# Order of the setup transfers and of the last down-weight load in a token, attention and expert kernel

## The diff under test

The scalar engine's queue waits for the token rows before it issues the 1 MB of output weights, and issues the attention weights behind its three stack copies. The sync engine's queue issues the five loads of the later layer's weights behind its stack copies and behind the first two chunks of expert weights. VectorE makes its bf16 constants ahead of the row sum and not behind the split. ScalarE waits for the scaled norm weights at the first chunk of expert weights, and no longer ahead of the first group's SiLU. The matmuls that fill TensorE's waits go from 10, 20 and 6 to 8, 30 and 8. In the last steps of the attention stage the load of the eighth down weights is issued ahead of `free_h2` of clip 14, and ScalarE's part of it stands behind the last clip's context copy (`c_copy_cx`), one step later than before.

```diff
-WARM = 10, 20, 6
+WARM = 8, 30, 8
@@ sync engine, setup
-            sp.dma_start(Wqkv[:, :, 0:D], ...).then_inc(s["ld_ffn"], 16)   # and 4 more: Wk, Wv, Wo, Wr
 
             sp.wait_ge(s["split_rows"], 1)
             for n, part in ((0, sp_h), (1, sp_m), (2, sp_l)):
                 sp.dma_start(Wst[ROWS * n:ROWS * (n + 1), :], part).then_inc(s["stacked"], 16)
...
             for n in range(NE * DC):
+                if n == 2:
+                    sp.dma_start(Wqkv[:, :, 0:D], ...).then_inc(s["ld_ffn"], 16)   # and 4 more
                 if n >= 2:
                     sp.wait_ge(s["w_split"], n - 1)
@@ sync engine, end of the attention stage
             load_down(6)
+            load_down(7)
             free_h2(LAST - 1)
-            load_down(7)
             keep_h2(LAST)
@@ scalar engine, setup
             def w_first_part(i, k):
                 n = 2 * i + k
+                if n == 0:
+                    act.wait_ge(s["setup_l2"], 1)
                 act.wait_ge(s[f"ld_wgu{k}"], i * 32 + 32)
...
+            act.wait_ge(s["ld_tok"], 16 * 7)
             act.dma_start(WoT[:], ...).then_inc(s["ld_wo"], 16)
-            for w, a in enumerate((aWq, aWk, aWv)):
-                act.dma_start(rawW[:, w], ...).then_inc(s["ld_attn"], 16)
             act.wait_ge(s["split_rows"], 1)
             for n, part in ((3, sp_h), (4, sp_m), (5, sp_h)):
                 act.dma_start(Wst[ROWS * n:ROWS * (n + 1), :], part).then_inc(s["stacked"], 16)
+            for w, a in enumerate((aWq, aWk, aWv)):
+                act.dma_start(rawW[:, w], ...).then_inc(s["ld_attn"], 16)
             act.wait_ge(s["ld_wo"], 16)
             A(flat(WoH), flat(WoT), ACT.Copy, scale=WS).then_inc(s["setup_wo_high"], 1)
             tok_copy_x(0, 0)
-            act.wait_ge(s["setup_l2"], 1)
             tok_silu(0, 0)
@@ scalar engine, step of the attention stage
                 c_copy_cx(k0)
+                d_first_part(k0, 7)
...
                 z_copy_context(k1, 1)
-                d_first_part(k1, 7)
                 b_copy_y(k3)
@@ vector engine, setup
             ch.link(V.tensor_scalar(raw0[:, MID:], raw0[:, MID:], WS, None, ALU.mult))
+            dve.wait_ge(s["ld_const"], 16)
+            V.tensor_copy(identb[:], ident)          # and 5 more, unchanged
             for i, (a, n) in enumerate(((0, 512), (512, 512), (MID, D))):
                 dve.wait_ge(s["csum_ps"], i + 1)
...
             V.tensor_tensor(sp_l, sp_d, sp_m, ALU.subtract).then_inc(s["split_rows"], 1)
-            dve.wait_ge(s["ld_const"], 16)
-            V.tensor_copy(identb[:], ident)          # and 5 more
             dve.wait_ge(s["ld_x"], 16)
```

More of the change, by code:

```diff
@@ L408, in _ @@
             sp.dma_start(l2c[:], ln2.rearrange("(c p) -> p c", p=128), allow_slow_non_contiguous=True).then_inc(s["ld_vec"], 16)
[L409 to L413, removed]
             sp.wait_ge(s["split_rows"], 1)
@@ L421, in _ @@
             for n in range(NE * DC):
+                if n == 2:
+                    sp.dma_start(Wqkv[:, :, 0:D], fWq.rearrange("(c p) n -> p c n", p=128)).then_inc(s["ld_ffn"], 16)
+                    sp.dma_start(Wqkv[:, :, D:D + nkv], fWk.rearrange("(c p) n -> p c n", p=128)).then_inc(s["ld_ffn"], 16)
+                    sp.dma_start(Wqkv[:, :, D + nkv:QKV], fWv.rearrange("(c p) n -> p c n", p=128)).then_inc(s["ld_ffn"], 16)
+                    sp.dma_start(Wo[:], fWo.rearrange("(c p) n -> p c n", p=128)).then_inc(s["ld_ffn"], 16)
+                    sp.dma_start(Wr[:], fWr.rearrange("(c p) n -> p c n", p=128)).then_inc(s["ld_ffn"], 16)
                 if n >= 2:
@@ L959, in tok_silu @@
                         w_first_part(i, m // 4)
+            act.wait_ge(s["ld_tok"], 16 * 7)
             act.dma_start(WoT[:], tWo.rearrange("(c p) d -> p c d", p=128)).then_inc(s["ld_wo"], 16)
-            for w, a in enumerate((aWq, aWk, aWv)):
-                act.dma_start(rawW[:, w], a.rearrange("(c p) h -> p c h", p=128)).then_inc(s["ld_attn"], 16)
             act.wait_ge(s["split_rows"], 1)
@@ L966, in _ @@
                 act.dma_start(Wst[ROWS * n:ROWS * (n + 1), :], part).then_inc(s["stacked"], 16)
+            for w, a in enumerate((aWq, aWk, aWv)):
+                act.dma_start(rawW[:, w], a.rearrange("(c p) h -> p c h", p=128)).then_inc(s["ld_attn"], 16)
             act.wait_ge(s["ld_wo"], 16)
@@ L1211, in _ @@
             ch.link(V.tensor_scalar(raw0[:, MID:], raw0[:, MID:], WS, None, ALU.mult))
+            dve.wait_ge(s["ld_const"], 16)
+            V.tensor_copy(identb[:], ident)
+            V.tensor_copy(identh[:], ident)
+            V.tensor_copy(maskqb[:], const_at("mask_q"))
+            V.tensor_copy(maskkb[:], const_at("mask_k"))
+            V.tensor_copy(beforeb[:], const_at("before"))
+            V.tensor_copy(run[:], const_at("ebase")).then_inc(s["setup_consts"], 1)
             for i, (a, n) in enumerate(((0, 512), (512, 512), (MID, D))):
@@ L1220, in _ @@
             V.tensor_tensor(sp_l, sp_d, sp_m, ALU.subtract).then_inc(s["split_rows"], 1)
-            dve.wait_ge(s["ld_const"], 16)
-            V.tensor_copy(identb[:], ident)
[L1224 to L1228, removed]
             dve.wait_ge(s["ld_x"], 16)
```

## What the kernel has to compute

```python
# tokens: x -> (B, n, 16), joined with a mask of ones -> xm (B, n, 32)
hid = silu(xm @ W_h + b_h)                 # 32 -> 1024
h = hid @ W_o + b_o + xm @ W_r + b_r       # -> 256
# attention
h = h + attn_ref(layernorm(h), Wq, bq, Wk, bk, Wv, bv)
# transformer layer with experts
n = layernorm(h)
y = rmsnorm(n, ln1_w)
ctx = causal_attention(rope(y @ Wq), rope(y @ Wk), y @ Wv)   # 16 heads, 4 of keys
r = clip(n + ctx @ Wo, -100, 100)
f = rmsnorm(r, ln2_w)
w = top2(softmax(f @ Wr))                  # 8 experts
h = h + clip(r + sum_e w[e] * ((silu(f @ Wg[e]) * (f @ Wu[e])) @ Wd[e]), -100, 100)
```

## Where the time went without the edit

| what | value |
|---|---|
| median of 3 runs | 1067.94 us (1064.23 to 1069.53) |
| profiled execution, own time | 1067.87 us |
| its span | 1066.1 us |
| mean granted clock of TensorE | 0.925 |
| PE busy / DVE / ACT / POOL | 916.7 (86%) / 696.6 (65%) / 526.5 (49%) / 325.6 us (31%) |
| granted clock, 10 to 20 us | 0.54 |
| granted clock, 34 to 45 us; PE and ACT busy | 0.58; 8.01 and 10.77 of 11.00 us |
| granted clock, 45 to 57 us; PE and ACT busy | 1.00; 11.63 and 10.91 of 12.00 us |
| granted clock, 57 to 111 us; PE busy | 1.00; 53.23 of 54.00 us |
| 256 KB of gate weights, issue to landing, median of 16 | 2.7 us |
| 512 KB of down weights, issue to landing, median of 8 | 4.1 us |

### Profiler output for the unedited kernel

The page is one execution under the profiler, slowest core; times in us unless marked ns, Lnnn a source line. Parts: engine busy times, 40 slices in busy tenths (PEclk is TensorE's granted clock), DMA queues, the critical chain, the costliest instruction groups (busy, mean ns, idle before and its releaser), DMA issues.

```text
span 1066.1 us, 22520 instructions
## 1 busy us (share of the span) xinstructions
PE 916.7 (86%) x6394; PEld 597.0 (56%) x6395; DVE 696.6 (65%) x1919; ACT 526.5 (49%) x1150; POOL 325.6 (31%) x515
## 2 busy tenths in 40 slices
PE   6699965799999999999899757359999999999960
PEld 1388754556666666666566423226666666666640
DVE  4588853679999999999898736334444444444435
ACT  1677713466777667766666535113333333333320
POOL 0000002124444444444344422213333333333330
PEclk7699986899999999999999868579999999999995
DMA  6122200001111101111111213133333333333339
GB/s 167 53 80 80 80 1 0 1 2 32 30 27 27 28 27 30 29 27 30 31 31 31 71 43 94 55 82 57 59 60 59 54 58 60 60 56 60 56 42 307
DMA packets 68557, 58.04 MB, mean 54 GB/s; under 512 B 25774, under 2 KB 60240, under 8 KB 68519
## 3 DMA queue, kind: packets, MB, share of 16 engines
q1 hardware_dynamic: 43529, 33.11, 11.8%
q0 software_dynamic: 18272, 17.83, 10.1%
q10 hardware_dynamic: 6718, 6.61, 2.0%
HBM read 29.76 MB, written 27.18 MB: 53 GB/s over the span
## 4 chain that ended last, share of the span: by engine, by line
PE 73%; DVE 8%; DMA 8%; ACT 4%; SPq 3%; issue 3%; POOL 1%; POOLq 0%; DVEq 0%; ACTq 0%
PE bank L877 17%; PE bank L892 8%; PE bank L565 5%; PE bank L605 4%; PE bank L713 4%; PE bank L678 3%; PE bank L751 3%; PE bank L709 3%; PE bank L884 3%; PE bank L738 3%; PE bank L735 3%; PE bank L776 3%; PE bank L631 2%; DMA x_rows<-pool 2%; PE bank L760 2%
## 5 line engine op out<-in xcount | busy, mean ns | idle before, releaser
L877 PE MATMUL bank<-WH,pool 128*128 x560 | 190.4, 381 | 1.8 <-DVE pool L1695 1.1
L1708 DVE TENSOR_TENSOR pool<-bank,pool 128x256 f16<-128x256 f32 x140 | 52.9, 419 | 166.1 <-ACT pool L1144 166.1
L1480 DVE TENSOR_REDUCE pool<-bank 125x4 f32<-125x500 f32 x192 | 125.0, 673 | 11.6 <-PE bank L713 6.8
L1864 POOL DMA_INDIRECT h_rows<-pool x70 | 108.8, 1555 | 24.3 <-issue 24.3
L1053 ACT ACTIVATE pool<-bank 125x500 f32<-125x500 f32 x192 | 107.0, 613 | 9.3 <-PE bank L738 8.8
L877 PE MATMUL bank<-WL,pool 128*128 x280 | 106.6, 381 | 0.0
L892 PE MATMUL bank<-pool 128*128 x840 | 105.1, 274 | 1.5 <-DVE pool L1708 1.4
L892 PEld LDWEIGHTS bank<-pool 128*128 128x128 f16 x840 | 75.8, 97 | 35.0 <-issue 24.8
L1741 POOL TENSOR_TENSOR gate_p<-mhalf 1x1 f32<-1x1 f32 x134 | 28.3, 212 | 218.7 <-DMA h_rows<-pool 117.1
L1154 ACT ACTIVATE pool<-bank,pool 128x256 f32<-128x256 f32 x70 | 33.1, 473 | 124.4 <-PE bank L892 124.4
L565 PE MATMUL bank<-pool 128*128 128x256 f16 x768 | 90.7, 275 | 0.7 <-DVE pool L1305 0.7
(11 more groups left out here) (259 smaller groups left out, 2008.3 us busy)
## 6 DMA issues: line engine op xcount, KB each, us to landing
pool<-x_rows SPq DMA_DIRECT2D x70, 128.0 KB, 2.4
pool<-in_L_ffn_Wg SPq DMA_DIRECT2D x16, 256.0 KB, 2.7
pool<-in_L_ffn_Wu SPq DMA_DIRECT2D x16, 256.0 KB, 2.9
pool<-in_L_ffn_Wd SPq DMA_DIRECT2D x8, 512.0 KB, 4.1
h_rows<-pool SPq DMA_DIRECT2D x16, 250.0 KB
pool<-h_rows SPq DMA_DIRECT2D x8, 448.0 KB
out<-pool ACTq DMA_DIRECT2D x8, 448.0 KB
pool<-x_rows SPq DMA_DIRECT2D x70, 6.0 KB, 1.7
```

Of the source, the lines that this page charges most:

```text
L877: last = mm(bank((G, U)[which], (F,)), xp[:, c], flat(wp[:, ds(e, 1), c, F * which:F * (which + 1)]), start=(c == 0 and n == 0), stop=(c = ...
L1480: V.tensor_reduce(heads_, bank(RING[n % 2], (2, 2, T), parts=T), AX.X, ALU.max).then_inc(s["b_s_max"], 1)
L1708: last = V.tensor_tensor(gaTl[:, half], bank((3, 5)[n], (2, 128)), gaTh[:, half], ALU.subtract)
L1864: P.indirect_dma_start(out=h2_rows, out_offset=bass.IndirectOffsetOnAxis(ap=meta[k].bitcast(i32)[:, NE:NE + 1], axis=0), in_=yo[par], in_o ...
```

## Timing with the edit

New time over old: 0.9907, so faster.

The kernel after took 1057.53 us (median of 5, 1055.39 to 1058.82), the kernel before 1067.16 us in the same comparison (median of 5, 1064.23 to 1069.53). The ratio is 0.9907, with a 95% interval of 0.9882 to 0.9931, so 9.9 us less, between 7.4 and 12.6. The profiled execution took 1055.39 us (span 1053.5), the fastest of its five. Against the span of before, 1066.1, it is 12.6 us shorter.

A forecast was written before the change was run, and what follows sets the result against it. The change was taken to act in two serial stretches, setup and end of attention, each with a transfer ending the last wait. 4 + 7 = 11 us from 1067.9 gave 1057 us, range 1051 to 1062.

The forecast's parts named there:

- 4 us in the setup: Setup: earlier token rows and stack copies bring the first hidden matmul from 33.53 to near 29.5 us, 4 us saved.
- 7 us at the end of the attention stage: End of attention: last context copy freed from the eighth down weights, 6.3 us earlier, plus 0.7 us from the clock.
- the clock's share: Output matmul at the end of attention: may regain some clock as TensorE no longer idles 7.03 us, another 0.7 us.
- The token rows: Setup: rows land about 2.7 us after issue, as for 256 KB of gate weights; near 6.5 us, 3.3 us earlier.
- The stack copies: Setup: 640 KB of weights removed ahead of three copies saves about 1.5 us; attention weights may take 0.8 back.
- the term of 0.8: Setup: us that the attention weights, now behind the other three stack copies, may take back from the 1.5 saved.
- The first groups only shift: First group behind the first hidden matmul: bound by ScalarE, 10.77 of 11 us busy, so it only shifts.
- the feared longer stay at 1.2 GHz: TensorE at 1.2 GHz through 57 us and the next group: some 25 us of matmuls double, 1082 us; slower overall 0.02.

The follow-up runs named there:

- The setup alone: The kernel after with the end of the attention stage put back as before; 1066.49 us against 1069.55 of the kernel before, ratio 0.9973.
- the end alone: The kernel before with only the eighth down weights loaded ahead of the release and their first part behind the last context copy; 1060.48 us, ratio 0.9911.

## Looking back

### Why the prediction was right, and where a step of it missed

The forecast was 1057 us, as a sum of 4 us in the setup and 7 us at the end of the attention stage; 1057.53 us were measured, against 1067.16 before (ratio 0.9907, so 9.9 us). The two terms were off in opposite directions, the end too low and the setup too high, and a gain that the prediction did not foresee hid part of the second: that the total is this close is in part luck. The main cause of the gain is the load of the eighth down weights. Before, it was issued at 670.97 us, behind a release that waits for scattered rows; ScalarE stood 7.66 us for these weights with the last context copy behind them in its order. After, it was issued at 658.12 us, ahead of the release, and the wait was gone. With the load and ScalarE's part of it alone moved, in the kernel before, the time fell by the ratio 0.9911 (0.9881 to 0.9942), about 9.5 us. The setup alone gave 0.9973 (0.9957 to 0.9988), about 2.9 us.

- **The end of the attention stage, forecast 7 us: right, with one part too small.** The step was that the context copy would start as soon as its transposes were done, 6.3 us earlier, and that the output matmul might win 0.7 us by a clock that no longer falls. In the profiles the wait shrank by 6.35 us and the matmul from 3.78 to 1.99 us, and the whole stretch from transposes to expert counts from 20.84 to 12.35 us (8.5 us), or to 13.52 with the end alone. Only the clock's share was sized low (1.8 us, and 0.45 for the next transposes). Before, TensorE idled 7.03 us ahead of that matmul and ran it at a granted clock of 0.50, which is 1.2 GHz; after, it idled 0.68 us and ran it at 1.00. With ScalarE's part of the load and its wait for the norm weights put back to their old places, and the same short idle time, the matmul nevertheless took 3.30 us in the one execution, so this share is not safe; why is open.
- **Which of the edits at the end did it.** With the load early but ScalarE's part of it at its old place, the context copy started 0.69 us behind its transposes, as in the kernel after. The order of the load and the release was the cause.
- **The token rows, forecast 3.3 us earlier: too low, in the good direction.** They landed in time for a row sum at 5.00 us and not 9.77, 1.2 us behind the end of the last issue, where 2.7 had been assumed from a 256 KB load. With 9.3 us of row sum and splits instead of 9.7, the first stack copy was issued at 14.32 and not 19.50 us, 5.2 us earlier.
- **The stack copies, forecast to gain 0.7 us and so to bring the first hidden matmul 4 us earlier: wrong.** This was the step that failed. The prediction took 1.5 us off for 640 KB of weights moved from in front of three of the copies and gave 0.8 back for the attention weights, now behind the other three. Measured, the copies lost 3.2 us: issued 5.2 us earlier, they let the matmul start only 2.0 us earlier (31.56 against 33.53). The prediction was right that the six copies are slow in themselves, 26 GB/s for 10 us. What it sized wrongly is what other transfers do to this time.
- **Why the copies got slower.** From first to last packet they took 14.8 us (15.96 to 30.76) where they had taken 10.9 (22.06 to 33.00). Their packets pass one at a time, from whichever queue, and before the change the two queues' copies took turns. After it, the packets of the sync engine's copies began at 23.01 us, 5.9 us behind their issue, when the scalar engine's had ended at 22.83. Against 107 ns a packet before, the first half then took 135 (why its packets were longer is open) and the second 152, as the attention weights' packets took turns with it. With the bias and norm loads put behind these copies, the two queues alternated again and the matmul started at 28.72 us, 2.8 earlier; with the attention weights behind them instead, at 29.79, 1.8 earlier, so the term of 0.8 for them was too small, and nothing was set down for the bias and norm loads that keep the second queue's copies back. The copies alone, each of 17 rows, are the larger cost: cut into 16 rows and 1 row they let the matmul start at 23.94 us, and the time fell to a ratio of 0.9815 (0.9785 to 0.9846) against 0.9907 for the kernel after.
- **What made up for it, by luck.** The prediction had no term for a table load of 1.28 us, which stood between the first hidden matmul and the first SiLU. One wait moved from ahead of that SiLU to a later place, and the load went into the idle time (22.09 us instead of 34.22). With the wait put back, the SiLU came 1.97 us behind the matmul and not 0.64. So the first SiLU gained 3.3 us, 2.0 by the matmul and 1.3 by the table, near the 4 that were forecast for another reason. What the other edits of the setup gave (the output weights held back, the five later loads, the place of the constants, the filler matmuls) was not measured one by one.
- **The first groups only shift: right.** From the first SiLU to the last clip's transposes, 632.95 us before and 631.98 after; over eight executions of kernels that hardly differ there it is 631.4 to 634.1 us. The granted clock was 1.00 in both from 45 to 111 us, so the feared longer stay at 1.2 GHz did not come.

That a 17-row copy stays on one DMA engine agrees with the Trainium skill, page "DMA: Bandwidth & Descriptors", section "Why a DMA increments its semaphore by 16 and not by 1": a copy is given the largest number of engines, up to 16, that divides the slowest dimension of both sides, so one for 17 rows and sixteen for 16. The traces agree: before the change the packets of both queues, 2560 bytes and mostly 102 ns each, passed one at a time, 107 ns apart on average, and the cut copies brought the matmul 7.6 us earlier. The same page, section "Queues, rings and completion order", says that each engine takes turns between the queues that have work for it. The packets that alternate before the change agree, and so do the 20 packets of the copies and 20 of the attention weights that take turns from 27 to 30 us after it. That the sync engine's copies waited here for 5.9 us behind bias and norm loads is measured. These were slow beside the 17-row copies of the other queue: the last of them took 7.5 us from issue to landing, and 3.4 with the copies cut into 16 rows and 1 row. How the turns add up to this time stays open.

### What to carry to other kernels

When an engine idles for a load, look at what the load's own queue waited for ahead of issuing it: a load that needs no permission should not stand behind one that waits. For a transfer that ends a serial stretch, look at its shape before its place in the queue: count its packets and the time between them, and if they come one by one, change the row count so that it can be spread. And look at what else stands in both queues then, for its packets take turns with them. When a wait is moved ahead of a ScalarE function or away from it, look where the table load goes.

### What the runs showed of the hardware

- A copy of 17 rows of 2560 bytes from SBUF to SBUF moved packet by packet, mostly 102 ns each, and a second queue with such copies added nothing: its packets took turns with those of the first. Six such copies took 10.9 us where the two queues' copies took turns, and 14.8 where bias and norm loads kept the second queue's back and attention weights took turns with them. Cut into 16 rows and 1 row, they let the matmul start 2.8 us after the last had been issued.
- Small loads ahead of a transfer in its queue can cost far more than their bytes. The norm weights' load (1 KB) took 7.5 us from issue to landing in the kernel after, while the other queue's 17-row copies ran, 3.7 before, when they had not yet begun to move, and 3.4 where they ran cut into 16 rows and 1 row. The lines of the DMA view, of the kernel after from 14 to 32 us, of the kernel before from 14 to 34 us, and with the copies cut from 16 to 23 us:

```profile
l2c<-in_L_ffn_ln_w SPq DMA_DIRECT2D x1, 1.0 KB, 7.5
```

```profile
l2c<-in_L_ffn_ln_w SPq DMA_DIRECT2D x1, 1.0 KB, 3.7
```

```profile
l2c<-in_L_ffn_ln_w SPq DMA_DIRECT2D x1, 1.0 KB, 3.4
```

- A table load of ScalarE (1.28 us) ran ahead of its function's wait for the matmul where that was the only wait between it and the instruction before: at 22.09 us, 9.5 us before the matmul. With a second wait in front, for norm weights that were ready at 27.60 us, it ran only at 34.22, behind the matmul. The runs don't show why it stood for both.
